# Weight maxima over six pairs of rows and splitting over nine, in a decoder layer with experts

### Which function is being tuned?

```python
x = _layernorm(x + _L0_attn_ref(x, ...), axis=-1)            # 16 heads, unit-length q and k
x = _layernorm(x + _L0_xattn_ref(x, ctx, ctx, mask, ...), axis=-1)
...
h = gelu(einsum('th,ehf->tef', x_flat, W1) + b1[None], approximate=False)
y = einsum('tef,efh->teh', h, W2) + b2[None]
out = einsum('teh,te->th', y, combine)                       # combine: the two best experts
sh = gelu(x_flat @ sW1 + sb1, approximate=False)
out = out + sh @ sW2 + sb2
```

### What does the change do?

The maxima are spread over six pairs of rows, 1 to 6, in every second slot. The splitting starts at pair 7 and takes nine pairs, four pieces of 1024 columns in each. There are four piece buffers instead of two; the piece q of a pair is loaded into buffer q right after the store of piece q of the pair before. The split buffers remain two. The clear of xs_dram is cut in nine parts of eight tiles instead of twelve of six. The part of the pair loop that is written out before its loop (PEEL) grows from 5 to 8 pairs.

```diff
-SPLIT_FROM = 4
+SPLIT_FROM = 7
 CLEARED = -(-BLOCKS * TILES // (PAIRS - SPLIT_FROM))
 SPLIT_COLS = W_COLS // ((PAIRS - SPLIT_FROM) * SPLITS // 2)
...
-        w_piece = [sb(f"w_piece{k}", [P, MAX_COLS]) for k in range(2)]
+        w_piece = [sb(f"w_piece{q}", [P, MAX_COLS]) for q in range(SPLITS)]
         w_split = [sb(f"w_split{k}", [P, PARTS, SPLIT_COLS], F16) for k in range(2)]
...
-        MAX_AT = [(i, p) for i in (1, 2, 3) for p in range(2 * SLOTS)][:MAX_PIECES]
+        MAX_AT = [(i, p) for i in range(1, SPLIT_FROM) for p in range(0, 2 * SLOTS, 2)][:MAX_PIECES]
...
             def load_split_piece(i, q):
-                sp.dma_start(w_piece[q % 2][:, 0:SPLIT_COLS], weights_of(q % 2)[:, split_cols(i, q)]).then_inc(piece_in[q % 2], 16)
+                sp.dma_start(w_piece[q][:, 0:SPLIT_COLS], weights_of(q % 2)[:, split_cols(i, q)]).then_inc(piece_in[q], 16)
...
-            load_max_piece(0)
-            load_max_piece(1)
+            for k in range(SPLITS):
+                load_max_piece(k)
...
                         sp.dma_start(w_parts[q % 2][:, :, cols], w_split[q % 2][:, :, :]).then_inc(split_stored[q % 2], 16)
-                        if q < 2:
-                            load_split_piece(i, q + 2)
-                        elif not last:
-                            load_split_piece(i + 1, q - 2)
+                        if not last:
+                            load_split_piece(i + 1, q)
...
-                if not (isinstance(i, int) and q < 2):
+                if not (isinstance(i, int) and i == SPLIT_FROM and q < 2):
                     act.wait_ge(split_stored[k], 16 * now)
-                act.wait_ge(piece_in[k], 16 * (MAX_PIECES // 2) + 16 * now + 16)
-                act.activation(w_split[k][:, HIGH, :], w_piece[k][:, 0:SPLIT_COLS], ACT.Copy, scale=scale[:, k:k + 1]
+                act.wait_ge(piece_in[q], 16 * (MAX_PIECES // SPLITS) + (16 * (i - SPLIT_FROM) + 16))
+                act.activation(w_split[k][:, HIGH, :], w_piece[q][:, 0:SPLIT_COLS], ACT.Copy, scale=scale[:, k:k + 1]
                                ).then_inc(w_high_ready[q], 1)
```

More of the change, by code:

```diff
@@ L279, in decoder @@
         mask_in, bias_set = sem("mask_in"), sem("bias_set")
-        piece_in = [sem(f"piece_in{k}") for k in range(2)]
+        piece_in = [sem(f"piece_in{q}") for q in range(SPLITS)]
         max_taken, own_max_ready, max_stored, max_loaded, scale_ready = map(
@@ L489, in load_max_piece @@
                 half, at = divmod(k * MAX_COLS, W_COLS)
-                sp.dma_start(w_piece[k % 2][:, :], weights_of(half)[:, at:at + MAX_COLS]).then_inc(piece_in[k % 2], 16)
+                sp.dma_start(w_piece[k % SPLITS][:, :], weights_of(half)[:, at:at + MAX_COLS]).then_inc(piece_in[k % SPLITS], 16)
             def load_split_piece(i, q):
-                sp.dma_start(w_piece[q % 2][:, 0:SPLIT_COLS], weights_of(q % 2)[:, split_cols(i, q)]).then_inc(piece_in[q % 2], 16)
+                sp.dma_start(w_piece[q][:, 0:SPLIT_COLS], weights_of(q % 2)[:, split_cols(i, q)]).then_inc(piece_in[q], 16)
             load_x(0, 0)
@@ L561, in stage_of @@
                         sp.wait_ge(max_taken, k + 1)
-                        if k + 2 < MAX_PIECES:
-                            load_max_piece(k + 2)
+                        if k + SPLITS < MAX_PIECES:
+                            load_max_piece(k + SPLITS)
                         else:
-                            load_split_piece(SPLIT_FROM, k % 2)
+                            load_split_piece(SPLIT_FROM, k % SPLITS)
                     if (i, p) == EXCHANGE:
@@ L1161, in piece_stage @@
                 if k is not None:
-                    dve.wait_ge(piece_in[k % 2], 16 * (k // 2) + 16)
-                    greatest(piece_max[:, k:k + 1], w_piece[k % 2][:, :]).then_inc(max_taken, 1)
+                    dve.wait_ge(piece_in[k % SPLITS], 16 * (k // SPLITS) + 16)
+                    greatest(piece_max[:, k:k + 1], w_piece[k % SPLITS][:, :]).then_inc(max_taken, 1)
                 if (i, p) == OWN_MAX:
@@ L1179, in weights_stage @@
                 dve.wait_ge(w_high_ready[q], i - SPLIT_FROM + 1)
-                dve.scalar_tensor_tensor(out=w_split[k][:, LOW, :], in0=w_piece[k][:, 0:SPLIT_COLS], scalar=scale[:, k:k + 1],
+                dve.scalar_tensor_tensor(out=w_split[k][:, LOW, :], in0=w_piece[q][:, 0:SPLIT_COLS], scalar=scale[:, k:k + 1],
                                          in1=w_split[k][:, HIGH, :], op0=ALU.mult, op1=ALU.subtract).then_inc(w_low_ready[q], 1)
```

### What did one profiled run look like?

One profiled execution on the slowest core, in us unless ns is written; L12 is line 12 of the kernel. 1 busy time (PEld: TensorE's weight loads), 2 busy tenths in 40 slices (PEclk: granted clock), 3 DMA queues, 4 the chain that ended last, 5 costly groups with the idle time before them and its releaser, 6 DMA issues.

```text
span 1366.2 us, 32669 instructions
## 1 busy us (share of the span) xinstructions
PE 1178.0 (86%) x11092; PEld 966.4 (71%) x11093; DVE 956.7 (70%) x2101; ACT 675.2 (49%) x1578; POOL 464.2 (34%) x432
## 2 busy tenths in 40 slices
PE   4587788999999999998759989999999999989860
PEld 2466666777767777676548978899999999877640
DVE  3899777888887888877477655666666666545766
ACT  1254566676666666676433434444444444443322
POOL 4334354445544554444017720211111112111222
PEclk9899999999999999999979999999999999999985
DMA  5566334433444334431358941111111111102447
GB/s 193 161 190 171 96 94 132 135 105 104 132 135 135 110 119 133 138 115 52 121 178 299 319 145 44 47 48 46 46 48 49 49 44 47 44 26 70 134 140 229
DMA packets 99480, 157.86 MB, mean 116 GB/s; under 512 B 9421, under 2 KB 78798, under 8 KB 99152
## 3 DMA queue, kind: packets, MB, share of 16 engines
q1 hardware_dynamic: 88528, 123.27, 29.3%
q10 hardware_dynamic: 4352, 16.78, 3.8%
q0 software_dynamic: 6528, 16.86, 3.4%
HBM read 99.05 MB, written 58.86 MB: 116 GB/s over the span
## 4 chain that ended last, share of the span: by engine, by line
PE 48%; issue 18%; DVE 10%; POOL 9%; DMA 7%; ACT 3%; POOLq 2%; DVEq 2%; SPq 1%; ACTq 0%
PE up_psum L1682 18%; PE down_psum L1689 18%; DMA w_piece<-W 6%; POOL qk_rn L721 5%; PE ps_self L1493 2%; PE ps_scores L1522 2%; PE ps_scores L1605 2%; PE ps_cross L1502 2%; PE ps_cross L1493 2%; PE xT_psum L1662 2%; DVE piece_max L1152 1%; PE ps_self L1487 1%; POOL rstd L714 1%; DVE qk L1041 1%; POOLq L814 1%
## 5 line engine op out<-in xcount | busy, mean ns | idle before, releaser
L949 ACT ACTIVATE hid<-up_psum,b_now,unscale 128x256 f32<-128x256 f32 (+1 forms) x448 | 219.9, 546 | 351.9 <-PE up_psum L1682 318.5
L1682 PE MATMUL up_psum<-xsT,w_all 128*128 128x256 f16 (+1 forms) x1920 | 241.3, 264 | 10.4 <-issue 8.9
L1689 PE MATMUL down_psum<-w_all,hid_parts 128*128 x1728 | 237.8, 274 | 0.1
L1682 PEld LDWEIGHTS up_psum<-xsT,w_all 128*128 x1920 | 177.4, 99 | 31.6 <-issue 12.1
L803 POOL DMA_INDIRECT y_dram<-ys,row_of x72 | 72.3, 1005 | 373.2 <-DVE ys L1420 366.0
L1219 DVE TENSOR_SCALAR hid_parts<-hid,scale 128x512 f16<-128x512 f32 x208 | 103.2, 496 | 125.2 <-ACT hid L949 124.9
L1689 PEld LDWEIGHTS down_psum<-w_all,hid_parts 128*128 128x128 f16 x1728 | 167.7, 98 | 20.9 <-issue 0.3
L721 POOL TENSOR_TENSOR qk_rn<-qk_ss,minus_half 128x32 f32<-128x32 f32 x32 | 175.6, 5488 | 14.7 <-DVE qk_ss L1069 14.7
L714 POOL TENSOR_TENSOR rstd<-mv,minus_half 128x1 f32<-128x1 f32 x96 | 57.5, 599 | 337.6 <-DVE mv L1017 337.5
L1221 DVE SCALAR_TENSOR_TENSOR hid_parts<-hid,scale,hid_parts 128x512 f16<-128x512 f32 x208 | 158.6, 763 | 15.7
L1689 PE MATMUL down_psum<-w_sh,hid_parts 128*128 128x256 f16 x768 | 113.1, 289 | 27.5 <-DVE hid_parts L1221 13.8
(11 more groups left out here) (209 smaller groups left out, 1980.1 us busy)
## 6 DMA issues: line engine op xcount, KB each, us to landing
w_piece<-W SPq DMA_DIRECT2D x36, 512.0 KB, 3.9
w_piece<-W SPq DMA_DIRECT2D x48, 384.0 KB, 3.8
w_parts<-w_split SPq DMA_DIRECT2D x48, 384.0 KB, 3.1
w_all<-w_parts ACTq DMA_DIRECT2D x16, 1024.0 KB, 8.6
xs_dram<-empty SPq DMA_DIRECT2D x12, 774.0 KB, 5.3
xs<-xs_dram SPq DMA_DIRECT2D x36, 258.0 KB, 2.7
y_in<-y_dram SPq DMA_DIRECT2D x16, 512.0 KB, 6.3
x_in<-x SPq DMA_DIRECT2D x32, 128.0 KB, 2.1
```

What stands on the lines that cost most here:

```text
L949: a = act.activation(hid[b % 2][:, at, rows], up_psum[:, b, at * ROWS_OF:(at + 1) * ROWS_OF][:, rows], ACT.Gelu, bias=b1_now[par][:, t, m: ...
L1682: t = pe.matmul(up_psum[:, b, at + h * n:at + (h + 1) * n], w1_of(one, a, c, m), xsT[par][:, x, c, h * n:(h + 1) * n], start=(k == 0), sto ...
L1689: d = pe.matmul(down_psum[t][:, 0:DIM], hid_parts[par][:, h, m, t * P:(t + 1) * P], w2_of(e[t] if isinstance(e, list) else e, a, m), start ...
```

### How fast was the old version?

| what | before |
|---|---|
| median of three runs | 1368.98 us |
| the profiled execution's own time | 1367.95 us |
| its span in the profile | 1366.2 us |
| PE busy (TensorE matmuls) | 1178.0 us, 86% |
| DVE busy (VectorE) | 956.7 us, 70% |
| ACT busy (ScalarE) | 675.2 us, 49% |
| POOL busy (GpSimd) | 464.2 us, 34% |
| maxima, DVE line 1152 | 36 of 1210 ns, from 38.8 to 147.3 us |
| high parts, ACT line 903 | 48 of 935 ns, from 170.4 to 617.8 us |
| low parts, DVE line 1180 | 48 of 1010 ns, from 182.1 to 629.4 us |
| ScalarE idle before line 903, for the piece's load | 48.2 us |
| share of the piece loads in the chain of waits that ended last | 6% |

### What was expected?

VectorE was taken to bound rows with maxima, TensorE and its dependences the splitting rows. From 1369 us, 15 off for maxima and 3 added for splitting gave 1357; stated as 1356 us, range 1340 to 1367.

### What happened to the run time?

About level: a run takes 0.42% more time than it did.

| | median | runs |
|---|---|---|
| before | 1369.39 us | 13, 1362.27 to 1372.85 |
| after | 1374.19 us | 13, 1370.47 to 1378.14 |

The ratio is 1.0042, with a 95% interval of 1.0024 to 1.0059: the change makes the kernel slower, by some 5 us (0.4%). The profiled execution of after took 1371.47 us, its span is 1369.4 us (before 1366.2 us). The engines are as busy as before: TensorE 1179.6 us, VectorE 956.5 us, ScalarE 674.8 us.

A forecast was written before the change was run, and what follows sets the result against it.

The forecast's parts named there:

- What bounds the rows: Attention rows: VectorE bounds those with maxima (22.22 us); TensorE and the dependences around it bound splitting rows (18.54 or 19.91 us).
- The wait stays with another name: Splitting pairs: ScalarE's wait for the piece becomes one for the split buffer's store behind the clear, perhaps 0.3 us different.
- Split pairs: +0.3 us each: Splitting pairs of the attention stage: each of nine pairs gets 0.3 us dearer, +3 us in all.
- 0.6 us for the longer pieces: Splitting pairs: four dearer pieces a pair, half of their extra cost on the path, 0.6 us a pair.
- a third dearer: Splitting work: each larger piece costs a third more, 0.34 us on VectorE and about 0.3 us on ScalarE.
- It costs at most 1.4 us a pair: Slow row of a splitting pair before the change: waiting for the piece's load costs at most 1.4 us a pair.
- The maxima: 15 us less: Rows with maxima: three or four maxima instead of seven, 19.2 us a row; 3.0 us off 5.1 rows removes 15 us.
- The larger unrolled part is small beside it: Pair loop: the larger written-out part, like the longer clear, is small beside the other terms; no size given.
- The sum: Whole kernel: 1369 us, less 15 for the maxima, plus 3 for the splitting pairs, gives 1357 us.
- The way to the other side: Splitting pairs: store lands 2 us later, nine pairs cost 2.5 us more each, about 1376 us; slower was given 0.07.

### Why was the prediction wrong?

The prediction was 1356 us, faster; measured were 1374.19 us against 1369.39. **The main cause: in the splitting pairs the store of a split buffer is issued behind a clear of xs_dram that the change had made a third larger, and ScalarE waits for that store up to 3.9 us, once a pair, before it can write the next high part; TensorE stands behind ScalarE, and its clock falls in five of the eight such rows that were counted.** With those two transfers swapped and nothing else, the changed kernel took 1350.86 us, 23 us less, and the wait fell from 34.6 to 1.9 us in all. How long TensorE waited for the copy behind ScalarE's wait tells the three kernels apart: 6.6 us in sixteen rows before, 13.7 us after, nothing with the swap.

**What bounds the rows.** The prediction had VectorE bound the rows with maxima, and TensorE with its dependences the others. The second is right: a row with neither maxima nor splitting took 18.63 us with TensorE busy 17.44 us, and six splitting rows freed of the wait, by the store issued ahead of the clear, took 18.33 to 19.05 us. The first is right only in part, as the maxima below show.

**"The wait stays with another name."** The step was that ScalarE, no longer waiting for the piece, would wait for the store behind the clear. Right, and seen outright: 3.77 us for the store at 382.12 us. The forecast that the new clear and store (1,544 KB) land as late as clear, store and load did before (1,542 KB, 6.9 us) was also near: 7.2 us. The Trainium skill, "DMA: Bandwidth & Descriptors", section "Queues, rings and completion order", says that a transfer's semaphore increment lands only after every earlier write of the same DMA engine. The trace agrees: the store behind the clear held ScalarE for 3.77 us, and the one issued ahead of the clear did not hold it in that row. Whether this order of the increments or only the clear's own traffic delays the store, no run here separates.

**"Split pairs: +0.3 us each."** This is the step that failed, with the most time in it. The working before it gave 0.6 us for the longer pieces and 0.3 us more or less for the wait, so 0.3 to 0.9 us, and the sum took the lowest. Eight pairs, sixteen rows, took 319.58 us in place of 305.89, 1.7 us each. The pieces of that, a pair: 0.7 us in the slow row, the one with the clear, at full clock (20.36 us in the mean of three, before 19.70), 0.4 us in the fast row (18.92 us, before 18.54), and 0.7 us of clock, which was not reckoned with at all. The first piece is seen in one row: ScalarE's copy x2T, for which TensorE waits, starts 8.3 us after the clear's issue (374.88 to 383.17 us) instead of 7.8 (343.14 to 350.96), from a landing 0.3 us later and a high part of 1.15 us, 0.2 us longer. (A piece had been taken as a third dearer; it was a quarter, 1277 ns for 1010 on VectorE and 1149 for 935 on ScalarE.) What the larger clear, the larger store and the longer high part cost one by one, no run separates. TensorE after the change, in a slow row with the clock at 1.00 (first two lines) and in one with 0.92:

```profile
344.25 0.61 PE L1491 MATMUL ps_cross<-w_gate,x2T 128*128 128x8 f32 x4 [1.53 <-ACT x2T L835]
344.72 1.11 PE L1491 MATMUL ps_self<-w_out,o1T 128*128 128x256 f32 x4
...
383.59 0.91 PE L1491 MATMUL ps_cross<-w_gate,x2T 128*128 128x8 f32 x4 [1.91 <-ACT x2T L835]
384.35 2.05 PE L1491 MATMUL ps_self<-w_out,o1T 128*128 128x256 f32 x4
```

The same place in a slow row before the change:

```profile
351.38 0.61 PE L1493 MATMUL ps_cross<-w_gate,x2T 128*128 128x8 f32 x4 [1.04 <-ACT x2T L837]
351.85 1.11 PE L1493 MATMUL ps_self<-w_out,o1T 128*128 128x256 f32 x4
```

After an idle time of 1.91 us the same four matmuls took 2.05 us instead of 1.11, and from 383.6 to 386.6 us the granted clock was 0.52, close to the lower level of 1.2 GHz; after 1.53 us it stayed at 2.4 GHz, as it did before the change after 1.04 us. Five of the eight slow rows show a mean clock of 0.92. Four of them take 21.3 to 21.9 us against 20.1 to 20.5 at 1.00: 4 times 1.3, or 5.3 us of the 13.7; the fifth, 20.41 us, is followed by the slowest fast row, 19.84 us. By the waits the loss adds up likewise: TensorE waited 7.1 us more for x2T in the sixteen rows (13.7 for 6.6), and the clock took the 5.3 us. The Trainium skill, "TensorE: Matmul & The Clock Gate", Part 1, says that "the default state is throttled, and activity releases the throttle"; the trace agrees, since the clock fell behind the longer stop and came back while TensorE worked.

**"It costs at most 1.4 us a pair."** The wait in the slow row of before was put at 19.91 - 18.54. That was about right: with four buffers loaded a pair ahead and all else as before, all splitting rows after the first few took 18.6 us and the kernel 1351.97 us, a ratio of 0.9887. What I didn't see is that there the wait shrinks to 1.75 to 2.2 us and costs nothing. The other half of the change, maxima spread and larger transfers, took this gain away: with it, and with two buffers, the kernel took 1414.09 us, so loading ahead gave 40 us of that back, and the change ended above the start.

**"The maxima: 15 us less."** After was 12.9 us ahead at the end of its maxima and 8.9 us ahead one row later, against 15 forecast. Rows with maxima took 20.35 us on average (183.1 us for nine) and not 19.2, since VectorE's order counts and not its sum: in every second row (four of the nine) a maximum that stands on VectorE right ahead of the copy PT, which TensorE reads next, makes TensorE stop for 1.8 us in place of 0.6, however idle VectorE is elsewhere. That is half of the difference; the rest is not traced to single instructions. The spread itself was worth 3 us: with the maxima dense in three pairs again the changed kernel took 1378.01 us. And the row in which the scales are worked out took 23.85 us instead of 21.36, since the clock fell behind its stop of 3.5 us.

**"The larger unrolled part is small beside it."** Right as far as measured: eight pairs written out in the kernel before gave a ratio of 1.0013 (0.9994 to 1.0033), and a row without preparation costs 18.6 us written out.

**The sum.** The forecast was -15 and +3. The trace has -8.9 up to the row in which the splitting begins, +13.7 in eight splitting pairs and +1.4 to the end of the stage; the rest is the expert stage, 3 us shorter in the one execution seen. The way to the other side that the prediction named, a store that lands late and nine pairs 2.5 us dearer each, is what happened, at 1.7 us, with the clock as a part of it that it had not named. That its 1376 us lies near the measured 1374.19 is partly luck: it counted the splitting some 7 us too dear and the gain of the maxima 6 us too high, and the two offset each other. What stays open is what makes the clock fall in one slow row and not in the next. TensorE's stops of 1.73, 1.76, 1.91 and 2.04 us were each followed by a fall and those of 1.53, 1.61 and 1.66 us were not, but the row with a stop of 1.51 us also shows 0.92.

### What carries over to other kernels?

When a buffer more takes a wait away, find the next transfer that guards the same instruction, and see what stands ahead of it in its queue: a store that frees a buffer goes ahead of bulk traffic that nobody waits for, and here that order was worth 23 us. A wait is free up to a length, here about 2 us, and beyond it it can cost more than its excess, since other rows and the clock follow; so fewer and larger transfers can lose what their number saves. Where an engine holds extra work in slots between others, ask what the instruction right behind each slot feeds, and not how busy the engine is.

### What did the runs show of the hardware?

The same stop of TensorE, 3.52 us before the change and 3.53 us after, was once followed by a granted clock of 1.00 and once by 0.50 for 5 us; with the maxima of the changed kernel dense again a stop of 3.53 us was followed by the slow form too (1.94 us for the matmuls that otherwise take 1.08). In the slow splitting rows a stop of 1.91 us was followed by a fall to 0.52, and one of 1.53 us by none. A transfer's landing followed the bytes issued ahead of it only loosely: clear and store of 1,158 KB let ScalarE go after 5.5 us, of 1,028 KB after 5.6 and 6.1 us (with 1,024 KB issued some 3 us before, against 768 KB in the first case), and of 1,544 KB after 7.2 us.
